# Loading and splitting six of eight experts' weights from attention step 20 on, in a fused two-layer attention and mixture-of-experts kernel

## The diff under test

Experts 0, 1, 5 and 6 are loaded at steps 20 to 23, copied at 22 to 25 and subtracted at 23 to 26. Experts 2 and 7 follow at 27/28, 28/29 and 29/30. Experts 3 and 4 are loaded at step 32 as before; the copy of 3 stays at step 32 and its subtraction at 33, those of 4 stay at 33 and 35. Expert 7's copy leaves step 32, and the subtractions of experts 6 and 7 leave step 32 as well. The loading queue waits for 16 finished tiles ahead of expert 0 and for 24 ahead of expert 2.

```diff
-LOAD_AT = {26: (0,), 27: (1,), 28: (2,), 29: (5,), 30: (6,), 31: (7,), 32: (3, 4)}
-HI_AT = {27: (0,), 28: (1,), 29: (2,), 30: (5,), 31: (6,), 32: (7, 3), 33: (4,)}
+LOAD_AT = {20: (0,), 21: (1,), 22: (5,), 23: (6,), 27: (2,), 28: (7,), 32: (3, 4)}
+HI_AT = {22: (0,), 23: (1,), 24: (5,), 25: (6,), 28: (2,), 29: (7,), 32: (3,), 33: (4,)}
 HI_ORDER = [e for es in HI_AT.values() for e in es]
-LO_AT = {28: (0,), 29: (1,), 30: (2,), 31: (5,), 32: (6, 7), 33: (3,), 35: (4,)}
+LO_AT = {23: (0,), 24: (1,), 25: (5,), 26: (6,), 29: (2,), 30: (7,), 33: (3,), 35: (4,)}
...
-                            if e == 0:
-                                sp.wait_ge(pv_d, T0 + NT * (B - 1) // B)
+                            if e in (0, 2):
+                                sp.wait_ge(pv_d, T0 + (16 if e == 0 else 24))
```

## The computation

```
for l in (0, 1):                                   # x: (4, 1024, 256), ctx: (4, 77, 192)
    x = x + tanh(g_xattn[l]) * attention(layernorm(x), ctx)   # 16 heads of 64, 77 keys, softmax, out @ Wo + bo
    x = x + tanh(g_ffn[l]) * moe_l(layernorm(x))
# moe_0: sigmoid gate + bias, top 2 of 8, y += (relu(x*w @ up_e.T) ** 2) @ dn_e.T    (256 -> 512 -> 256)
# moe_1: softmax gate, top 2 of 8, y += w * (gelu(x @ w1_e) @ w2_e)                  (256 -> 512 -> 256)
```

## The kernel as it stood

| | before |
|---|---|
| time, median of 3 runs | 1365.58 us (1362.07, 1365.58, 2055.04) |
| profiled execution, own time | 1358.32 us |
| profiled execution, span | 1356.6 us |
| mean granted TensorE clock | 0.973 |
| TensorE matmul busy | 1254.4 us (92%) |
| VectorE busy | 1056.1 us (78%) |
| ScalarE busy | 824.7 us (61%) |
| GpSimd busy | 560.6 us (41%) |
| chain that ended last | TensorE 48%, VectorE 36%, issue 7% |

### Profiler output for the unedited kernel

The page is one execution under the profiler, slowest core; times in us unless marked ns, Lnnn a source line. Parts: engine busy times, 40 slices in busy tenths (PEclk is TensorE's granted clock), DMA queues, the critical chain, the costliest instruction groups (busy, mean ns, idle before and its releaser), DMA issues.

```text
span 1356.6 us, 35235 instructions
## 1 busy us (share of the span) xinstructions
PE 1254.4 (92%) x8504; PEld 1137.2 (84%) x8505; DVE 1056.1 (78%) x3880; ACT 824.7 (61%) x3094; POOL 560.6 (41%) x586
## 2 busy tenths in 40 slices
PE   7989999999877999999998999999998569999997
PEld 6879999999765888888887898889887559999996
DVE  4769999999997666666666799999999856666664
ACT  3467777778753666666653777777777434444442
POOL 2403444444553244444461124343435624444444
PEclk9999999999888999999999999999998779999999
DMA  6101222124444344444440112121244324544443
GB/s 173 41 20 56 66 74 79 61 80 137 137 145 143 65 77 76 75 75 76 73 92 8 44 52 80 61 80 60 80 157 141 109 61 76 82 77 76 77 77 52
DMA packets 98206, 110.90 MB, mean 82 GB/s; under 512 B 11824, under 2 KB 88880, under 8 KB 98096
## 3 DMA queue, kind: packets, MB, share of 16 engines
q1 hardware_dynamic: 71504, 73.68, 18.4%
q0 software_dynamic: 26592, 35.93, 15.5%
HBM read 62.05 MB, written 47.51 MB: 81 GB/s over the span
## 4 chain that ended last, share of the span: by engine, by line
PE 48%; DVE 36%; issue 7%; POOL 3%; ACT 2%; DMA 1%; SPq 1%; POOLq 0%; DVEq 0%; ACTq 0%
PE SC L521 8%; PE SC L523 8%; PE SC L522 8%; DVE EX L1037 8%; PE PT L727 5%; DVE nmx L993 5%; DVE PTl L983 4%; PE SC L579 3%; DVE xn L1089 2%; PE MB L521 2%; PE MB L523 2%; PE MB L522 2%; POOL rstd L1406 2%; DVE x L1025 2%; PE PT L579 2%
## 5 line engine op out<-in xcount | busy, mean ns | idle before, releaser
L822 ACT ACTIVATE EX<-SC,nmx 128x77 f32<-128x77 f32 x1024 | 319.9, 347 | 51.1 <-DVE nmx L993 50.9
L822 ACT ACTIVATION_READ_ACCUMULATOR EX<-SC,nmx 128x1 f32 x1024 | 233.5, 228 | 0.0
L521 PE MATMUL YB<-VW,PTh 128*128 128x256 f32 x640 | 201.5, 315 | 3.4 <-DVE PTl L983 1.7
L522 PE MATMUL YB<-VW,PTh 128*128 128x256 f32 x640 | 184.8, 289 | 0.0
L523 PE MATMUL YB<-VW,PTl 128*128 128x256 f32 x640 | 184.5, 288 | 0.0
L1459 POOL DMA_INDIRECT x_between<-yt,spot x71 | 110.1, 1551 | 150.1 <-DMA x_between<-yt,spot 106.2
L1459 POOL DMA_INDIRECT out<-yt,spot x71 | 110.1, 1551 | 149.7 <-DMA out<-yt,spot 84.6
L1414 POOL DMA_INDIRECT expert_rows_in<-xn,slot x128 | 140.0, 1094 | 57.8 <-issue 28.9
L810 ACT ACTIVATE PTh<-PT 128x512 fp32r<-128x512 f32 (+1 forms) x192 | 103.1, 546 | 86.9 <-PE PT L597 86.9
L1406 POOL TENSOR_TENSOR rstd<-vre,neghalf 128x1 f32<-128x1 f32 x64 | 35.2, 550 | 278.4 <-DVE vre L1137 278.4
L521 PE MATMUL SC<-A,xTh 128*128 128x462 f32 (+1 forms) x384 | 141.4, 368 | 7.0 <-DVE xTl L1109 4.8
(11 more groups left out here) (273 smaller groups left out, 3630.8 us busy)
## 6 DMA issues: line engine op xcount, KB each, us to landing
xgt<-expert_rows_in SPq DMA_DIRECT2D x142, 132.0 KB
Wraw<-in_up SPq DMA_DIRECT2D x16, 512.0 KB, 5.0
Wraw<-in_dn SPq DMA_DIRECT2D x16, 512.0 KB, 5.9
xin<-in_x SPq DMA_DIRECT2D x32, 128.0 KB, 2.1
xr<-in_x SPq DMA_DIRECT2D x32, 128.0 KB, 2.7
x_between<-x SPq DMA_DIRECT2D x32, 128.0 KB, 2.5
xin<-x_between SPq DMA_DIRECT2D x32, 128.0 KB, 2.1
xr<-x_between SPq DMA_DIRECT2D x32, 128.0 KB, 2.7
```

The source lines that it names most:

```text
L521: mm(ps, hi_w, hi_m, start=first, stop=False)
L522: mm(ps, hi_w, lo_m, start=False, stop=False)
L822: m = f(EX[:, q, h * NKEY:(h + 1) * NKEY], SC[g][:, k:k + NKEY], ACT.Exp, bias=nmx[:, q, h:h + 1], accum_out=esum[:, q, h:h + 1])
```

## Measured

Change in run time: +0.22%.

| | before | after |
|---|---|---|
| time, median of 20 runs each | 1363.4 us | 1365.38 us |
| ratio after / before, 95% interval | | 1.0022 (1.0012 to 1.0033) |
| profiled execution, own time | 1358.32 us | 1367.89 us |
| profiled execution, span | 1356.6 us | 1366.2 us |
| mean granted TensorE clock | 0.973 | 0.971 |

The change made the kernel slower by 0.22% of 1363.4 us, 3.0 us (1.6 to 4.5). The ratio leaves out disturbed runs. The two profiled executions differ by 9.6 us, more than the times do; 7.0 us of it lie in steps 20 to 33 of the two layers, the rest mostly in steps whose code is the same. The profiled execution of before took 5.1 us less than the median of its runs, that of after 2.5 us more.

The account below looks back on a forecast made before the run. The prediction took VectorE's stream to bound the attention: +6.0 us for two subtractions and -4.5 us from step 32 make +1.5 us a layer, +3 us over two, less 1 us for the clock; forecast 1367 us, 1355 to 1380.

Parts of the forecast that it names:

- VectorE bounds the full steps and the change removes no work from it: Attention: VectorE is busy 9.84 to 10.00 of 10 us; the same eight subtractions, eight copies and 1 MB loads remain.
- a low-part subtraction in a full step costs 3.0 us: Experts 6 and 7, moved from step 32 into full steps, cost VectorE 1.62 plus 1.38 us each, +6.0 us a layer.
- four of the moves swap full steps for full steps at 0 us: Moving four subtractions from steps 28 to 31 to steps 23 to 30 costs 0 us, all these steps being full.
- step 32 gives back 4.5 us for its two subtractions: Step 32: 1.4 us until the PV product binds, 1.2 us of multiply, about 2 us of earlier product; together -4.5 us.
- one long fall of the clock becomes two short ones and gives back 1 us: TensorE clock: one long drop near 360 us may become two short ones around empty steps 27 and 28, -1 us.
- The strong case for a slower kernel: Clock low from step 24 to 31, TensorE setting steps: 32 us over two layers, about 1398 us; slower by over 2% 0.04.

## Afterwards

### Why the prediction was nearly right

The prediction was 1367 us (1355 to 1380), about 2 us slower; measured were 1365.38 us and a ratio of 1.0022 (1.0012 to 1.0033), 3.0 us slower.

The main cause: the attention is a software pipeline of steps over 32 tiles. In its full steps VectorE sets the pace; from step 31 on the last tiles thin the work out (the draining steps), and without the subtractions VectorE waits for TensorE there. The change moves three of a layer's eight low-part subtractions out of draining steps 31 and 32 into full ones. Each makes a full step 2.66 us longer (12.01 against 9.35 us), and gave back 1.5 to 2.3 us where it had stood. With only the subtractions put back to their old steps, and the early loads and copies kept, the kernel took 0.9995 (0.9978 to 1.0012) of the time before.

- **That VectorE bounds the full steps and the change removes no work from it: right.** It was busy 1056.1 us before and 1055.8 us after. A full step with a subtraction took 12.01 us in both kernels.
- **That a low-part subtraction in a full step costs 3.0 us, its own 1.62 and 1.38 us in which VectorE stands still beside GpSimd's part: right in kind, 0.3 us too high.** It cost 2.66 us. VectorE does not stand still: a layernorm multiply that takes 0.47 us alone is stretched to 1.66 us, which adds 1.19 us. With GpSimd's part given to VectorE it took 0.41 us, and the kernel 0.9886 (0.9864 to 0.9908) of the time before.
- **That four of the moves swap full steps for full steps at 0 us: wrong for one.** Expert 5 left step 31, which already drains: it took 10.45 us with its subtraction and 8.80 us without. The move gave 1.65 us back in layer 0 and 1.46 us in layer 1 and cost 2.66 us, some 1.0 and 1.2 us that the sum left out.
- **That step 32 gives back 4.5 us for its two subtractions: about right.** It gave 3.93 us in layer 0 and 4.66 us in layer 1. As was said, what then holds the step is the PV product (probabilities times folded values), for which VectorE waits 1.60 us at its end in layer 0.
- **That one long fall of the clock becomes two short ones and gives back 1 us: wrong, with the wrong sign.** In layer 0 the long fall stayed, in step 30 (0.74 before, 0.73 after; the step gained 0.35 us), and the four subtractions that now stand in a row at steps 23 to 26 added others. In the full step behind them, which has no subtraction, a clock of 0.84 cost 1.0 us (10.36 against 9.35 us), and 0.6 us in layer 1. Setting the subtractions one step apart did not help: two such steps of layer 0 then took 10.4 us, and the kernel 1.004 (1.0026 to 1.0053) of the time before.
- **The strong case for a slower kernel, 1398 us by a clock that stays low for eight steps, did not come.** Between steps 23 and 31 it fell for single steps and was back at 1.00 in the next.

By layer the sum as traced is 8.65 (steps 20 to 30) - 1.65 (step 31) - 3.93 (step 32) + 1.51 (step 33) = 4.6 us and 9.02 - 1.46 - 4.66 - 0.53 = 2.4 us. That is 7.0 us, more than the 3.0 us of the timed runs. Step 33 was in no term of the prediction. Its 1.51 us in layer 0 come from GpSimd's part, which there stretched the multiply that TensorE waits for to 1.77 us; before, the multiply took 0.47 us and an instruction behind it was stretched. The rest of the difference between one profiled execution and the timed runs stays open. What the prediction left out or had with the wrong sign is by the traces larger than the 2 us that it forecast, so that the time came out 1 us from it is in part luck.

### What to carry to other kernels

Filler work belongs where its engine waits anyway. In this pipeline those were the draining steps, though they were not free: a subtraction cost 1.5 to 2.3 us there and 2.66 us in a full step. Ask of every step that gives or takes work whether the engine idles in it, and count a step as full only if its length without the filler is that of the steady ones (9.35 us here, against 8.80 in the first draining step). Work that is split between VectorE and GpSimd has to be priced with what it does to the instructions beside it: GpSimd's 640 columns saved VectorE 0.67 us of its own and stretched one multiply beside them by 1.2 us.

### What the runs showed of the hardware

- GpSimd's subtraction of 128x640, 1.57 us long, stretched many of the VectorE instructions that met it: a 128x256 multiply from 0.47 to 1.66 us at L1160, another to 1.62 us at L1089, and the 128x2 instruction at L1093 to 1.52 us. Not all were: a 128x512 subtraction (L983) that ran partly beside it took 0.69 us as elsewhere. In step 33 it mattered which one it met: the step took 7.9 to 8.9 us where the multiply was spared and 10.2 to 11.0 us where it was stretched.
- A low clock cost nothing in one step that VectorE held: 12.02 us at 0.86 against 12.01 us at 1.00. It was not free in every such step: step 30 of layer 0 took 12.03 us at 0.86, with the subtractions one step apart, and 12.95 us at 0.74 before. In a full step without a subtraction a clock of 0.84 cost 1.0 us (10.36 against 9.35 us). In other such steps in which TensorE was short of work (busy 6.99 of 9.29 us) the clock stayed at 1.00.
- Loading 1 MB of weights a step did not slow the full steps: step 22 of after took 9.11 us at 191 GB/s, and step 22 of before 9.14 us.
